# One VectorE reduction over two neighbouring PSUM banks in a causal attention kernel

**Profile.** The page is one execution under the profiler, slowest core; times in us unless marked ns, Lnnn a source line. Parts: engine busy times, 40 slices in busy tenths (PEclk is TensorE's granted clock), DMA queues, the critical chain, the costliest instruction groups (busy, mean ns, idle before and its releaser), DMA issues. The chain is left out here.

```text
span 763.4 us, 16804 instructions
## 1 busy us (share of the span) xinstructions
PE 719.7 (94%) x5263; PEld 446.5 (58%) x5263; DVE 569.2 (75%) x1085; ACT 429.4 (56%) x906; POOL 153.2 (20%) x247
## 2 busy tenths in 40 slices
PE   3799999999996699999999999999999999977997
PEld 3688888888883355454455555445454544432886
DVE  1666566666658678998999899899989989930565
ACT  3203333334234167777787787778778777766432
POOL 4001212222225012112122212211221221111120
PEclk8799999999997589999999999999999999999899
DMA  9502324232285762463266236326524622010344
GB/s 304 192 14 83 119 90 127 86 131 81 96 158 146 124 101 48 56 96 73 32 87 87 46 56 94 61 35 94 80 43 67 96 58 39 3 57 17 111 163 150
DMA packets 43804, 68.70 MB, mean 90 GB/s; under 512 B 10060, under 2 KB 27676, under 8 KB 43716
## 3 DMA queue, kind: packets, MB, share of 16 engines
q1 hardware_dynamic: 43700, 65.05, 40.1%
q0 software_dynamic: 64, 3.15, 1.0%
HBM read 44.90 MB, written 24.12 MB: 90 GB/s over the span
## 5 line engine op out<-in xcount | busy, mean ns | idle before, releaser
L1212 DVE TENSOR_REDUCE top<-psum 128x1 f32<-128x512 f32 (+3 forms) x608 | 360.7, 656 | 31.5 <-PE psum L1059 14.3
L1001 ACT ACTIVATE prob<-psum 128x512 f32<-128x512 f32 (+1 forms) x512 | 256.0, 583 | 98.7 <-PE psum L1094 98.3
L1111 PE MATMUL psum<-prob,vq 128*32 128x512 f32 (+3 forms) x1536 | 165.2, 502 | 1.9 <-POOL prob L951 1.5
L1094 PE MATMUL psum<-qT,kT 63*128 63x512 f32 (+3 forms) x768 | 156.0, 405 | 5.4 <-DMA qT<-mrow 3.9
L1073 PE MATMUL psum<-kT,qT 60*128 60x512 f32 (+3 forms) x768 | 156.5, 415 | 4.3 <-DVE top L1212 3.5
L1094 PEld LDWEIGHTS psum<-qT,kT 63*128 63x128 f32 x768 | 80.8, 188 | 129.4 <-DVE top L1212 61.6
L951 POOL TENSOR_SCALAR_AFFINE_SELECT prob<-prob 128x512 f32<-128x512 f32 x128 | 81.2, 634 | 365.1 <-ACT prob L1001 247.8
L1073 PEld LDWEIGHTS psum<-kT,qT 60*128 60x128 f32 x768 | 82.6, 193 | 35.8 <-DVE top L1212 10.4
L1059 PE MATMUL psum<-mask_k,mask_q 64*128 64x128 bf16 (+1 forms) x704 | 77.2, 274 | 3.1 <-DVE top L1212 1.9
L337 POOL TENSOR_TENSOR part<-full,part 128x512 fp32r<-128x512 f32 x32 | 41.2, 1289 | 191.1 <-ACT part L333 191.0
L665 PE MATMUL psum<-wt_hi,xT_hi 128*128 128x512 f32 x256 | 73.1, 407 | 1.2 <-DVE wt_lo L748 1.2
(11 more groups left out here) (92 smaller groups left out, 575.6 us busy)
## 6 DMA issues: line engine op xcount, KB each, us to landing
kT<-k_scratch SPq DMA_DIRECT2D x96, 128.0 KB
qT<-q_scratch SPq DMA_DIRECT2D x96, 128.0 KB
q_scratch<-part SPq DMA_DIRECT2D x32, 256.0 KB, 2.2
k_scratch<-part SPq DMA_DIRECT2D x32, 256.0 KB, 2.2
xt<-_attn_hidden_states_dram SPq DMA_DIRECT2D x16, 256.0 KB, 2.7
xc<-_attn_hidden_states_dram SPq DMA_DIRECT2D x16, 256.0 KB, 2.8
out_dram<-y SPq DMA_DIRECT2D x16, 256.0 KB, 2.0
z_all<-in_L_attn_w_qkv_dram SPq DMA_DIRECT2D x2, 1024.0 KB, 6.5
```

The lines of the kernel that those rows point to most:

```text
L1001: act.activation(prob[u % NPROB][:, 2 * j + g, 0:w], src[:, 0:w], ACT.Exp).then_inc(exp_done, 1)
L1094: mm = pe.matmul(ring[(at + g) % RING][:, k * w:(k + 1) * w], kT[s][rows, p, kb * P:(kb + 1) * P], qT[s][rows, p, q0:q0 + w], start=True, ...
L1111: mm = pe.matmul(out_t[32 * h:32 * h + 32, q0 - CW * c:q0 - CW * c + w], vq[s][:, kb, h, :], prob[u % NPROB][:, h, 0:w], start=(u == first ...
L1212: v.tensor_reduce(dst, src, AX.X, ALU.max).then_inc(red_done, 1)
```

**Timings so far.**

| what | value |
|---|---|
| median of 3 runs | 769.41 us (768.26 to 791.15) |
| profiled execution, its own time | 765.16 us |
| its span in the trace | 763.4 us |
| TensorE busy (matmul) | 719.7 us, 94% |
| VectorE busy | 569.2 us, 75% |
| ScalarE busy | 429.4 us, 56% |
| GpSimd busy | 153.2 us, 20% |
| maxima, `TENSOR_REDUCE` | 608 instructions, 360.7 us, 656 ns each |
| exponentials, two forms | 512 and 128 instructions, 256.0 and 56.3 us |

**Task.**

```python
# x: (2, 1024, 512) float32, 32 heads of 16
xn = layernorm(x)
qkv = clip(einsum('bsd,ed->bse', xn, w_qkv), -8, 8)
q, k, v = split(qkv, 3)
q, k = layer_norm(q, q_ln_w, q_ln_b), layer_norm(k, k_ln_w, k_ln_b)
scores = einsum('bqhd,bkhd->bhqk', heads(q), heads(k)) * 16**-0.5
scores = where(causal, scores + slopes[:, None, None] * rel, -inf)    # rel = k_pos - q_pos
attn = einsum('bhqk,bkhd->bqhd', softmax(scores), heads(v))
s = einsum('bsd,ed->bse', attn, w_out)
g = silu(xn @ W.T + bias + lora(xn))
out = x + s * g
```

**Change tried.** Where the two banks of a slot are neighbours in the ring and the slot has fewer than four pieces, `maxima` issues one `tensor_reduce` over both banks; otherwise it issues two as before. TensorE signals once for a slot, at its last matmul, and VectorE signals once for a slot, at its last instruction; all waits on these counters are halved to match. `normalise` works on both banks of the turned output with one reciprocal and one multiplication instead of two of each. The waits on banks that a reduction holds read the slot's count.

```diff
-        red_out = [sem(f"red_out{g}") for g in range(2)]
+        red_out = sem("red_out")
@@ TensorE: bank_free
                     else:
-                        pe.wait_ge(red_done, 2 * red_base(before, of) + count(of, "red", back) + 1)
+                        pe.wait_ge(red_done, red_base(before, of) + count(of, "red", back) // 2 + 1)
@@ TensorE: maxima_slot
-                            if x == n - 1 and (several or not diag):
-                                mm.then_inc(red_out[g], 1)
                     if diag and not several:
                         for j in range(2):
                             for g in range(2):
                                 mm = mask(j, g, banks[g][:, w - P:w], P, False, j == 1)
-                                if j == 1:
-                                    mm.then_inc(red_out[g], 1)
+                    mm.then_inc(red_out, 1)
@@ VectorE
-                def maxima(slot, banks, pieces):
+                def maxima(slot, at, pieces):
+
                     p, qb, kc = pieces[0]
                     w, n, e = piece_cols(qb, kc), len(pieces), SB * kc + qb - 4 * kc
-                    for g in range(2):
-                        v.wait_ge(red_out[g], slot + 1)
-                        src = banks[g][:, 0:n * w]
+                    pair = at % RING + 1 < RING and n < 4
+                    v.wait_ge(red_out, slot + 1)
+                    for g in [slice(0, 2)] if pair else [slice(g, g + 1) for g in range(2)]:
+                        src = psum[:, (at + g.start) % RING:(at + g.start) % RING + g.stop - g.start, 0:n * w]
                         if n == 1:
-                            dst = top[:, g, p, e:e + 1]
+                            dst = top[:, g, p, e]
                         elif n == 2:
-                            dst, src = top[:, g, :, e], src.rearrange("r (p w) -> r p w", p=2)
+                            dst, src = top[:, g, :, e], src.rearrange("r g (p w) -> r g p w", p=2)
                         else:
-                            dst, src = top[:, g, :, 0:SB + 1:SB], src.rearrange("r (p e w) -> r p e w", p=2, e=2)
-                        v.tensor_reduce(dst, src, AX.X, ALU.max).then_inc(red_done, 1)
+                            dst, src = top[:, g.start, :, 0:SB + 1:SB], src.rearrange("r g (p e w) -> r (g p) e w", p=2, e=2)
+                        ins = v.tensor_reduce(dst, src, AX.X, ALU.max)
+                    ins.then_inc(red_done, 1)
@@
-                def normalise(n, slot, banks):
-                    for c in range(2):
-                        v.wait_ge(red_out[c], slot + 1)
-                        o = banks[c].rearrange("p (b h x) -> p b h x", b=4, h=QH)
-                        v.reciprocal(inv[:, 4 * c:4 * c + 4, :], o[:, :, :, HD]).then_inc(inv_done, 1)
-                        v.wait_ge(inv_done, 2 * n + c + 1)
-                        dst = attn[:, bass.ds(n, 1), 4 * c:4 * c + 4, :].rearrange("p a b (h d) -> p (a b) h d", h=QH)
-                        v.tensor_tensor(dst, o[:, :, :, 0:HD], inv[:, 4 * c:4 * c + 4, :].unsqueeze(3).broadcast_to([P, 4, QH, HD]),
-                                        ALU.mult).then_inc(red_done, 1)
+                def normalise(n, slot, at):
+                    v.wait_ge(red_out, slot + 1)
+                    o = psum[:, at % RING:at % RING + 2, :].rearrange("p c (b h x) -> p (c b) h x", b=4, h=QH)
+                    v.reciprocal(inv[:, :, :], o[:, :, :, HD]).then_inc(inv_done, 1)
+                    v.wait_ge(inv_done, n + 1)
+                    dst = attn[:, bass.ds(n, 1), :, :].rearrange("p a b (h d) -> p (a b) h d", h=QH)
+                    v.tensor_tensor(dst, o[:, :, :, 0:HD], inv[:, :, :].unsqueeze(3).broadcast_to([P, SB, QH, HD]),
+                                    ALU.mult).then_inc(red_done, 1)
```

More of the change, by code:

```diff
@@ L237, in pairs_before @@
     return sum(unit_pairs(x) for x in range(u) if has_unit(left, x))
+assert RED_AT[TURN_R] % RING + 1 < RING
 assert count(BUFS, "exp") == FULL_E == count(2, "exp") and count(2, "red") == 2 * NRED
@@ L287, in build @@
         wo_lo = qT[1][:, :, :].rearrange("p a (b d) -> p (a b) d", d=D)
-        attend_stage(nc, sem, bank, turner, quad_in, qT, kT, v_all, ident, mask_q, mask_k, attn, w_out, wo_hi, wo_lo, stage)
+        attend_stage(nc, sem, psum, bank, turner, quad_in, qT, kT, v_all, ident, mask_q, mask_k, attn, w_out, wo_hi, wo_lo, stage)
         combine_stage(nc, sem, bank, x_in, wo_hi, wo_lo, z_all, at, staged, stage, ident, out)
@@ L809, in _, with attend_stage @@
                 groups(v, body)
-def attend_stage(nc, sem, bank, turner, quad_in, qT, kT, v_all, ident, mask_q, mask_k, attn, w_out, wo_hi, wo_lo, stage):
+def attend_stage(nc, sem, psum, bank, turner, quad_in, qT, kT, v_all, ident, mask_q, mask_k, attn, w_out, wo_hi, wo_lo, stage):
     with ExitStack() as ctx:
@@ L953, in step @@
                     if left == LAST:
-                        pool.wait_ge(red_done, 2 * red_base(n, left) + count(left, "red"))
+                        pool.wait_ge(red_done, red_base(n, left) + count(left, "red") // 2)
                         stage(pool, 0, 0, 0)
@@ L979, in take_weights @@
                             if left == LAST and r in WO_SLOTS:
-                                act.wait_ge(red_out[x], red_base(n, left) + r + 1)
+                                act.wait_ge(red_out, red_base(n, left) + r + 1)
                                 act.activation(wo_hi[:, 2 * r + x, :], ring[(RED_AT[r] + x) % RING], ACT.Copy).then_inc(wo_hi_done, 1)
@@ L1036, in bank_free @@
                             else:
-                                pe.wait_ge(red_done, uses[-1] + 1)
+                                pe.wait_ge(red_done, uses[-1] // 2 + 1)
                         if at % RING == HRING:
@@ L1124, in turn_output @@
                         if left == FIRST:
-                            pe.transpose(ring[at % RING][:, 0:P], ident[:, :], ident[:, :]).then_inc(red_out[c], 1)
+                            mm = pe.transpose(ring[at % RING][:, 0:P], ident[:, :], ident[:, :])
                             continue
@@ L1130, in turn_output @@
                             mm = pe.transpose(ring[at % RING][:, b * P:(b + 1) * P], oT[c][:, b * P:(b + 1) * P], ident[:, :])
-                        mm.then_inc(red_out[c], 1)
+                    mm.then_inc(red_out, 1)
                 def turn_out_weights(n, left, r):
@@ L1140, in turn_out_weights @@
                             mm = pe.transpose(ring[at % RING][:, t * P:(t + 1) * P], wo_raw[:, t, dc * P:(dc + 1) * P], ident[:, :])
-                        mm.then_inc(red_out[x], 1)
+                    mm.then_inc(red_out, 1)
                 pe.wait_ge(loaded[0], LOADS + LOADED0)
@@ L1146, in head_free @@
                         if 2 * r + g >= HRING:
-                            pe.wait_ge(red_done, 2 * r + g - HRING + 1)
+                            pe.wait_ge(red_done, r - HRING // 2 + 1)
                     maxima_slot(0, MAX[r], [ring[(2 * r + g) % HRING] for g in range(2)], head_free)
@@ L1151, in _ @@
                 if HEAD_ROWS:
-                    pe.wait_ge(red_done, 2 * HEAD - HRING + 1)
+                    pe.wait_ge(red_done, HEAD - HRING // 2 + 1)
                     turn_rows(0, 0, ring[2 * HEAD % HRING])
@@ L1199, in _ @@
             def _(v):
-                def maxima(slot, banks, pieces):
+                def maxima(slot, at, pieces):
                     p, qb, kc = pieces[0]
                     w, n, e = piece_cols(qb, kc), len(pieces), SB * kc + qb - 4 * kc
-                    for g in range(2):
-                        v.wait_ge(red_out[g], slot + 1)
-                        src = banks[g][:, 0:n * w]
+                    pair = at % RING + 1 < RING and n < 4
+                    v.wait_ge(red_out, slot + 1)
+                    for g in [slice(0, 2)] if pair else [slice(g, g + 1) for g in range(2)]:
+                        src = psum[:, (at + g.start) % RING:(at + g.start) % RING + g.stop - g.start, 0:n * w]
                         if n == 1:
-                            dst = top[:, g, p, e:e + 1]
+                            dst = top[:, g, p, e]
                         elif n == 2:
-                            dst, src = top[:, g, :, e], src.rearrange("r (p w) -> r p w", p=2)
+                            dst, src = top[:, g, :, e], src.rearrange("r g (p w) -> r g p w", p=2)
                         else:
-                            dst, src = top[:, g, :, 0:SB + 1:SB], src.rearrange("r (p e w) -> r p e w", p=2, e=2)
-                        v.tensor_reduce(dst, src, AX.X, ALU.max).then_inc(red_done, 1)
+                            dst, src = top[:, g.start, :, 0:SB + 1:SB], src.rearrange("r g (p e w) -> r (g p) e w", p=2, e=2)
+                        ins = v.tensor_reduce(dst, src, AX.X, ALU.max)
+                    ins.then_inc(red_done, 1)
                 def split(c, chain, slots):
-                    v.wait_ge(red_done, 2 * slots)
+                    v.wait_ge(red_done, slots)
```

(30 more changed lines are left out.)

**Forecast.** VectorE and TensorE were both taken as close to full, with VectorE not alone setting the pace. A faster VectorE would give back some 0.5 us a quad, about 8 us in all: 762 us, between 745 and 778.

**Effect.** Change in run time: +2.2%.

The kernel after takes 786.04 us (median of 4 runs, 785.24 to 787.88). The ratio to the kernel before is 1.0217, with a 95% interval of 1.0183 to 1.025: it is about 2.2% slower, clear of noise, though the interval leaves open whether by more than 2%. The kernel before has four runs by now, 768.26, 769.41, 780.32 and 791.15 us. The profiled spans are 783.5 and 763.4 us, and the attention stage makes nearly the whole difference. One quad, from the first transpose of one turned output to that of the next, takes 28.34 us after (28.33 to 28.37) and 26.90 us before (26.75 to 26.94; the mean of twelve quads each).

What follows compares the result with a forecast made beforehand.

Steps and rivals of the forecast that it cites:

- the price of the later signals: Paired slots in attention: first bank back after some 1,215 ns instead of 683, reduction starting only when both banks are full.
- the sum: Whole kernel: the time before less about 8 us, some 0.5 us a quad, giving 762 us.
- an outcome at its edge: Attention stage: TensorE held 0.15 us in half of 240 paired slots more than the gain repays; ends near 787 us.
- The relief of VectorE: Attention stage: 15 of 19 slots of maxima paired, plus some 0.3 us from normalisation, relieve VectorE of about 2.6 us a quad.
- 150 ns of fixed cost: Each VectorE reduction: about 150 ns fixed plus 1.04 ns a column, so a paired slot takes about 1,215 ns instead of 1,366.
- TensorE has little to gain from a faster VectorE: Attention stage: most of TensorE's 46.8 us of waits for VectorE are hidden; the real part is some 0.5 us a quad.
- The way to the other side: Attention stage: TensorE held 0.15 us in half of 240 paired slots, near 787 us; slower by over 2% had chance 0.12.
- a saving of 0.3 us: Normalisation of the turned output: some 0.3 us of VectorE's relief of about 2.6 us a quad.

**Why the prediction was wrong.**

**The main cause is the late release of PSUM banks.** With one release per slot, the first of a slot's two banks stays taken until the reduction of both is over, and TensorE, which takes the seven banks in a fixed order, stops for it. With nothing but that late release put into the kernel before, one quad rose from 26.90 to 28.83 us and the kernel became 3.4% slower. One start signal per slot in the kernel before, by itself, added 0.22 us a quad. With one start and one release signal per slot, a merged normalisation and single reductions a quad took 29.02 us; the wide reductions, put on top of that, brought it down by 0.67 to 28.34 us, the kernel after. So the account of a quad is about +1.93 (release) +0.22 (start) -0.67 (wide reductions), near the measured +1.44 us, and the 14 quads between the first and the fifteenth turned output give 20.0 of the 20.1 us by which the span grew.

**The step that failed is the price of the later signals, which the sum put at nothing.** The forecast of 762 us is the time before less 8 us of gain, 0.5 us a quad. It said that a slot's first bank would come back later and that its reduction would start later, but it charged this only to an outcome at its edge. In its place the runs showed 1.93 us a quad for the release and 0.22 us for the start, about three times the gain of the wide reductions.

**The relief of VectorE was mis-sized.** The forecast took 2.6 us a quad off VectorE, from 150 ns of fixed cost in each reduction. Its sum used only 0.5 us of that, so this is not what made it wrong. But reductions that follow each other without a wait overlap by more than half of the 150 ns. Four single reductions of the kernel before, in a row on its timeline, and two wide ones of the kernel after:

```profile
453.23 2.48 DVE L1212 TENSOR_REDUCE top<-psum 128x1 f32<-128x512 f32 x4 [0.51 <-PE psum L1059]
```

```profile
305.85 2.35 DVE L1212 TENSOR_REDUCE top<-psum 128x2 f32<-128x1024 f32 x2
```

Four times 683 ns would be 2.73 us; they take 2.48, since each starts 0.60 us after the one in front. Two wide ones take 2.35 us, so a merged slot saves about 0.065 us and not 0.15. VectorE's busy time in a quad fell from 24.6 to 23.4 us (274.16 of 300 us at 26.90 us a quad; 248.07 of 300 at 28.34), which is 1.2 us with the normalisation included. The page of the kernel before gave the hint: the group of 341 reductions was busy for 214.0 us, where 341 times its mean of 683 ns is 232.9 (busy time counts an overlap once). The Trainium skill, "VectorE: DVE Perf Modes", section "The DRAIN you can't avoid", says that the next instruction does not start until the pipe is empty, and adds that one that is not held starts earlier. This trace agrees with the addition, by the 0.60 us from start to start of reductions that last 0.68. The Trainium skill, "VectorE: DVE Perf Modes", section "Rules for kernel authors", advises for chained VectorE instructions to cut their count and not the semaphores. The runs fit both halves: with the same signals, the 15 reductions fewer in a quad brought it from 29.02 to 28.34 us, while one release signal per slot instead of two, with the same instructions, cost 1.93 us.

**That TensorE has little to gain from a faster VectorE was about right, and did not decide.** The forecast read most of TensorE's waits for VectorE as gaps hidden behind the product with the values, and left 0.5 us a quad to be won. The wide reductions did bring 0.67 us a quad once the signals had moved, and the gaps in front of the weight loads for the exponentials stayed: their three largest groups came to 77.6 us in 300 us before and 77.1 after. But that reading took the waits of the old release times as given, and the change moved those times.

**The way to the other side was named and priced, but held unlikely.** The forecast had TensorE held for 0.15 us in half of the paired slots, more than the gain repays (1.1 us a quad), to end near 787 us, and gave slower by over 2% a chance of 0.12. The kernel takes 786.04 us, and a bank that comes back late is the mechanism. That the two times are so near is partly luck: 0.60 of the measured 1.44 us a quad come from the normalisation, which that price did not hold. The price was also applied to slots with a wide reduction only, and the late release hits the others as well. In the kernel after, a slot whose banks straddle the end of the ring is reduced by two instructions as before, within the group below, but releases both banks at its end:

```profile
309.93 3.55 DVE L1212 TENSOR_REDUCE top<-psum 128x4 f32<-128x1024 f32 x4 [0.26 <-PE psum L1074]
...
312.40 0.18 PEld L1092 LDWEIGHTS psum<-qT,kT 63*128 63x128 f32 x1 [0.51 <-DVE top L1212]
...
314.14 0.96 DVE L1212 TENSOR_REDUCE top<-psum 128x2 f32<-128x768 f32 x1 [0.66 <-PE psum L1060]
```

The group is one wide reduction, the two single ones of the straddling slot, and another wide one. TensorE's second matmul of a pair of exponentials, at 312.40 us, needs the first bank of the straddling slot and gets it only after both, with 0.51 us of idle weight loader in front; VectorE then runs dry for 0.66 us. That this wait ended on the straddling slot is read from the order of the ring's places and from the times in the trace (its first reduction ends at 311.75 us, its second at 312.35); no run restored that slot's release by itself, so what these slots cost in all is not shown.

**The normalisation was counted as a saving of 0.3 us and is the largest single step of the loss.** Merging it delays its start until both halves are transposed and keeps the first bank until the one multiplication ends. Behind it a quad is 0.52 us late, and no later step that was read from the trace adds more than 0.3 us. With the normalisation put back into halves, each with its own signals, a quad took 27.74 instead of 28.34 us and the kernel 775.03 instead of 786.04 us. That run moved the start and the release together, so their shares stay open.

**What to carry to other kernels.**

When two instructions on a ring of buffers are merged into one, write down for each buffer when it was released and when it will be, and look up which instruction takes that buffer next; here a saving of 0.065 us a slot did not pay for holding a bank 0.5 us longer. Take what a merge saves from the distance between the starts of such instructions in a row, not from their durations. If a merge is wanted where buffers are short, keep one signal per buffer wherever two instructions remain; here that was run for the normalisation alone, where two instructions and two signals in place of one won 0.60 us a quad, and the kernel was still slower than before.

**What the runs showed of the hardware.**

Reductions from PSUM that wait for nothing start 0.60 us apart while each lasts 0.68 us (512 columns), and wide ones of 1,024 columns about 1.13 us apart while each lasts 1.22 us; the fixed cost that a merge can save is therefore about 0.065 us, less than half of the 0.15 us that a straight line through the durations gives. One reduction across the border of two neighbouring banks takes 1,220 ns, no more than its columns explain (1,215 by that line). And the costs of the two signals nearly added up in this loop: 0.22 and 1.93 us a quad alone, 2.12 us together (with a merged normalisation).
